# A transformer block on one core: the first turn begun with 22 of its score maxima made instead of 32

**Trace summary.** How to read it: one execution, slowest core, us unless ns; L and a number is a source line. 1 busy time by engine, 2 the same in 40 slices (tenths; PEclk the granted TensorE clock), 3 DMA queues, 4 the chain that set the end, 5 groups by cost and what they waited for, 6 DMA issues and landing times.

```text
span 656.1 us, 10736 instructions
## 1 busy us (share of the span) xinstructions
PE 597.8 (91%) x3118; PEld 326.8 (50%) x3119; DVE 369.2 (56%) x860; ACT 254.6 (39%) x519; POOL 218.3 (33%) x284
## 2 busy tenths in 40 slices
PE   4989999999999999999999999987988889896981
PEld 3443242333333333333343566576967777785571
DVE  6385767776785567964763595343333333332483
ACT  3215456647655365532765301223332332233100
POOL 6100000000207202083128623515555554655332
PEclk9968999999999699996999999999899997998997
DMA  6250171004013130121002396244434544430591
GB/s 208 47 187 16 33 207 41 7 17 105 6 30 107 40 96 13 34 89 42 2 1 90 131 379 166 83 130 128 129 121 138 143 121 138 125 92 16 202 373 65
DMA packets 42343, 67.18 MB, mean 102 GB/s; under 512 B 9291, under 2 KB 32212, under 8 KB 41948
## 3 DMA queue, kind: packets, MB, share of 16 engines
q1 hardware_dynamic: 30208, 45.62, 23.7%
q0 software_dynamic: 7680, 16.87, 7.4%
q10 hardware_dynamic: 4416, 4.20, 1.9%
HBM read 38.93 MB, written 27.51 MB: 101 GB/s over the span
## 4 chain that ended last, share of the span: by engine, by line
PE 69%; DVE 7%; issue 7%; DMA 4%; SPq 4%; another core or an unknown queue 3%; POOL 3%; ACT 2%; ACTq 0%; DVEq 0%; POOLq 0%
PE ps L863 21%; PE ps L876 9%; PE ps L1089 6%; PE ps L1110 5%; PE ps L812 5%; PE ps L960 4%; PE ps L834 3%; DMA dispatched<-h_odd,slot_i 3%; DVE max_q L1201 3%; PE ps L889 3%; PE ps L821 3%; PE ps L1075 2%; SPq L439 2%; POOL dispatched L525 2%
## 5 line engine op out<-in xcount | busy, mean ns | idle before, releaser
L1201 DVE TENSOR_REDUCE max_q<-ps 128x1 f32<-128x512 f32 x256 | 164.0, 685 | 88.0 <-PE ps L834 76.7
L691 ACT ACTIVATE probs<-ps 128x512 f32<-128x512 f32 x256 | 138.2, 596 | 120.4 <-PE ps L863 104.5
L834 PE MATMUL ps<-k_rows,q_rows 31*128 31x512 f32 x512 | 156.5, 685 | 3.0 <-issue 1.5
L863 PE MATMUL ps<-q_rows,k_rows 32*128 32x512 f32 x512 | 153.9, 654 | 1.8 <-DVE max_q L1201 0.9
L545 POOL DMA_INDIRECT results<-y_sb,dest x96 | 94.6, 985 | 96.6 <-ACT y_sb L740 72.9
L863 PEld LDWEIGHTS ps<-q_rows,k_rows 32*128 32x128 f32 x512 | 45.0, 187 | 77.6 <-ACT probs L691 49.9
L1089 PE MATMUL ps<-up_sb,oT 128*128 x384 | 75.5, 341 | 6.8 <-DVE oT L1565 5.0
L876 PE MATMUL ps<-probs,v_ext 128*32 128x512 f32 x512 | 69.6, 616 | 1.1 <-ACT probs L691 1.1
L1089 PEld LDWEIGHTS ps<-up_sb,oT 128*128 128x128 f32 x384 | 63.8, 197 | 10.1 <-issue 9.7
L1110 PE MATMUL ps<-down_sb,e_hidT 96*128 x192 | 54.9, 411 | 5.4 <-issue 4.0
L1565 DVE COPY oT<-ps 128x512 f32<-128x512 f32 x48 | 32.9, 688 | 47.0 <-PE ps L1075 26.1
(11 more groups left out here) (180 smaller groups left out, 706.5 us busy)
## 6 DMA issues: line engine op xcount, KB each, us to landing
xe<-dispatched SPq DMA_DIRECT2D x96, 129.0 KB
up_sb<-results SPq DMA_DIRECT2D x16, 512.0 KB, 7.5
up_sb<-in_up SPq DMA_DIRECT2D x2, 3072.0 KB, 15.6
dispatched<-pad_rows SPq DMA_DIRECT2D x33, 129.0 KB, 4.1
down_sb<-in_down SPq DMA_DIRECT2D x1, 3072.0 KB, 32.0
x<-in_x ACTq DMA_DIRECT2D x4, 512.0 KB, 4.9
q_rows<-qk_raw SPq DMA_DIRECT2D x64, 32.0 KB, 1.9
k_rows<-qk_raw SPq DMA_DIRECT2D x64, 32.0 KB, 1.9
```

What stands on the lines that cost most here:

```text
L691: act.activation(probs[:, u % 8, :], ps[:, st_bank(t.b, g, u), :], ACT.Exp).then_inc(exp_done, 1)
L834: pe.matmul(ps[:, banks[u % len(banks)], :], q_rows[32 * i:32 * i + ONE, b % 2, g, qt * P:(qt + 1) * P], k_rows[32 * i:32 * i + ONE, b % 2 ...
L863: pe.matmul(ps[:, st_bank(b, g, n), :], k_rows[32 * i:32 * i + 32, b % 2, g, kt * P:(kt + 1) * P], q_rows[32 * i:32 * i + 32, b % 2, g, :] ...
L1201: dve.tensor_reduce(max_q[:, g % 2, qt, i:i + 1], ps[:, banks[(16 * g + n) % len(banks)], :], AXX, ALU.max).then_inc(max_done, 1)
```

**Timings so far.**

| | before |
|---|---|
| median of 3 runs | 653.93 us |
| profiled execution, its own time | 657.85 us |
| its span | 656.1 us |
| TensorE matmul busy | 597.8 us (91%) |
| VectorE busy | 369.2 us (56%) |
| ScalarE busy | 254.6 us (39%) |
| mean granted TensorE clock | 0.947 |
| `score_max` (L1201), 256 maxima | 164.0 us, 685 ns each |
| first turn, by its first matmul and that of the second turn | 49.18 to 127.83 us |

**Computes.**

```python
mod = (_silu(L0_c) @ L0_wmod).reshape(4, 6, 1, -1)
sa, ca, ga, sb, cb, gb = (mod[:, n] for n in range(6))
h = _layernorm(x) * (1 + ca) + sa
xq, xk, xv = (h @ wq.T, h @ wk.T, h @ wv.T)          # each as (sample, 512, 16 heads, 16)
scores = einsum('bqhd,bkhd->bhqk', xq, xk)
probs = softmax(scores)
x = x + ga * (einsum('bhqk,bkhd->bqhd', probs, xv) @ wo.T)
h = _layernorm(x) * (1 + cb) + sb
x = x + gb * (shared_expert(h) + sum over the 4 chosen experts)
```

**Change tried.** Before the first turn 6 instead of 16 scores of the second group are made, so 22 scores and maxima in all. The other ten are spread over the first turn: at ten of its 32 places three scores are made in place of two. They go into three PSUM banks where they had five. The maxima of the first turn are transposed at places 6, 12, 19 and 26 (before: 0, 8, 16 and 24), and TensorE enters the turn after 16 maxima instead of 32. The other turns keep their order.

```diff
--- before.py
+++ after.py
@@ -57,8 +57,8 @@
 
     LEAD = ("TP0", "TP1", "QK0", "QK1", "QK2", "QK3", "V0", "V1", "MAX3")
 
-    FIRST = {"MAX0": 0, "TP0": 1, "TP1": 3, "QK0": 5, "QK1": 7, "MAX1": 8, "MOD0": 9, "MOD1": 11, "V0": (13, 15),
-             "MAX2": 16, "MODT": 17, "QK2": (19, 21), "QK3": 23, "MAX3": 24, "V1": (27, 29), "NT0": 30, "NT1": 31}
+    FIRST = {"TP0": 1, "TP1": 3, "QK0": 5, "MAX0": 6, "QK1": 7, "MOD0": 9, "MOD1": 11, "MAX1": 12, "V0": (13, 15),
+             "MODT": 17, "MAX2": 19, "QK2": (19, 21), "QK3": 23, "MAX3": 26, "V1": (27, 29), "NT0": 30, "NT1": 31}
 
     MIDDLE = {"MAX0": 0, "QK0": 1, "WO0": 3, "WO1": 5, "MAX1": 8, "QK1": 9, "V0": (11, 13), "HT0": 14, "HT1": 15,
               "MAX2": 16, "LOG": 17, "QK2": (19, 21), "QK3": 23, "MAX3": 24, "RANK": 25, "V1": (27, 29), "NT0": 30, "NT1": 31}
@@ -292,6 +292,7 @@
         PAIRS = MT // 2
         WO_G_AT = (18, 20, 22, 26)
         ONE = P // G - 1
+        AHEAD = 22
 
         def apart(eng):
 
@@ -323,6 +324,17 @@
         def h2_columns(s, k):
 
             return h2T[:, s, k, :] if s < B - 1 else h2T_late[:, k, :]
+
+        def scores_at(t, place):
+
+
+            if t.mod:
+                ahead = range(AHEAD + 2 * place + (32 - AHEAD) * place // 32, AHEAD + 2 * place + 2 + (32 - AHEAD) * (place + 1) // 32)
+            elif place < 16 or t.pre:
+                ahead = range(32 + 2 * place, 34 + 2 * place)
+            else:
+                ahead = ()
+            return [(t.b + u // 64, u // 16 % NG, u % 16) for u in ahead]
 
         def st_bank(b, g, n):
 
@@ -656,8 +668,9 @@
 
             def between(t, place):
 
-                if t.att and place % 8 == 0 and (place < 24 or t.pre):
-                    negate_max(t, place // 8)
+                for g in range(NG):
+                    if t.at(f"MAX{g}", place):
+                        negate_max(t, g)
                 for k in range(KD):
                     if t.at(f"TP{k}", place):
                         to_hT(t, f"TP{k}", t.b + 1)
@@ -968,8 +981,9 @@
                         values(t.b, g, place // 2 % 4 - 1)
                     elif g or t.post:
                         values(t.b if g else t.b - 1, (g - 1) % NG, TJ - 1)
-                if place % 8 == 0 and (g < 3 or t.pre):
-                    turn_max(t, g)
+                for m in range(NG):
+                    if t.at(f"MAX{m}", place):
+                        turn_max(t, m)
                 for k in range(KD):
                     if t.at(f"TP{k}", place):
                         tokens_to_columns(t, f"TP{k}", t.b + 1)
@@ -1005,12 +1019,8 @@
                     for u in range(0, 16, step):
                         for n in range(u, u + step):
                             scoreT(t.b, g, n)
-                        if step == 2:
-                            for n in (u, u + 1):
-                                if g < 2:
-                                    score(t.b, g + 2, n)
-                                else:
-                                    score(t.b + 1, g - 2, n)
+                        for bgn in scores_at(t, 8 * g + u // 2):
+                            score(*bgn)
                         for n in range(u, u + step, 2):
                             between(t, 8 * g + n // 2)
 
@@ -1044,10 +1054,10 @@
                 if n in (3, 7):
                     project_v(lead, n // 4)
             turn_max(lead, 3)
-            for n in range(16):
-                score(0, 1, n, SC + ST[0:2])
-
-            pe.wait_ge(max_done, 32)
+            for n in range(AHEAD - 16):
+                score(0, 1, n)
+
+            pe.wait_ge(max_done, 16)
             pe.wait_ge(ones_ld, 16)
             turn(turns[0])
             pe.wait_ge(sh_ld, 48)
@@ -1500,14 +1510,10 @@
                         weights_end(t)
 
             def turn(t):
-                for g in range(NG):
-                    for u in range(16):
-                        if g < 2:
-                            score_max(t.b, g + 2, u)
-                        elif t.pre:
-                            score_max(t.b + 1, g - 2, u)
-                        if u % 2:
-                            between(t, 8 * g + u // 2)
+                for place in range(32):
+                    for bgn in scores_at(t, place):
+                        score_max(*bgn)
+                    between(t, place)
 
             def finish(t):
 
@@ -1551,8 +1557,8 @@
             for n in range(16):
                 score_max(0, 0, n, SC + ST[0:2])
             minus_mean_over_deviation(TJ, NT, 2)
-            for n in range(16):
-                score_max(0, 1, n, SC + ST[0:2])
+            for n in range(AHEAD - 16):
+                score_max(0, 1, n)
             for t in turns:
                 turn(t)
             finish(fin)
```

**Predicted.** VectorE's sixteen maxima were taken to set the pace ahead of the first turn, TensorE inside it. From 653.9 us, 5 us for the earlier start came off and 27 us for shared rows were added: 676 us, range 663 to 687 us.

**Outcome.** The edit cost 3.7% of the run time.

The changed kernel is slower: the ratio to the kernel before is 1.0373 (95% interval 1.0303 to 1.0443), which on 654.42 us (the median of ten executions of the kernel before) is 24 us. The median of all ten executions is 689.79 us (677.41 to 696.06), 35 us more than before; the ratio gives less because it rests on the two executions in which TensorE's mean granted clock was highest (0.947) and leaves out the eight at 0.923 to 0.935. The profiled execution took 684.36 us, with a span of 682.6 us.

The account below looks back on a forecast made before the run.

Parts of the forecast that it names:

- Price of a place that shares rows: First turn, 28 of 32 places: two scores on one row group run in turn, 0.85 to 1.07 us more each, 24 to 30 us together.
- Earlier start: Ahead of the first turn: six maxima and the first group's transfers end near 44 us, so the turn begins about 5 us earlier.
- The clock: First places of the first turn: sharing rows costs more there, as the clock is 0.57; no separate size given.
- Rivals: First turn: same-row scores overlap or use the next place's free rows, leaving only the 5 us gain, 649 us; chance faster 0.15.
- The sum: Whole kernel: 653.9 - 5 + 27 = 676 us, with later turns untouched and moving by as much.

**Why the prediction was right in direction and mechanism, and where its terms missed.**

The main cause of the loss is that the change puts scores and transposed scores on the same groups of 32 TensorE rows. A score fills only a quarter of the array; the kernel before ran two `score` and two `scoreT` at every place (one of the 32 steps of a turn) on four different groups. Which group a score uses follows from its number modulo 4, so beginning the turn ten scores earlier shifted the groups, and at 28 of 32 places two matmuls had to use one group in turn. The prediction said this and counted the 28 places. With the heads of the scores reordered so that 11 places share, and nothing else of the change touched, the ratio to the kernel before fell from 1.0373 to 1.0175; with shared rows put alone into the kernel before it was 1.0809; with the transposes moved as in the change, but all 32 scores made ahead and no shared rows, it was 1.0049.

- **Price of a place that shares rows** (predicted 0.85 to 1.07 us more, 24 to 30 us in all): mis-sized a little. A place took 1.91 us against 1.07, so 0.84 more, or 28 x 0.84 = 24 us; the first turn, the attention of the first sample, grew by 21 us in terms of full clock (length times mean granted clock: 111.95 x 0.87 = 97.4 against 78.44 x 0.97 = 76.1). That part of the 24 us filled stalls fits two places of the kernel before, which already took 1.99 and 1.94 us (from 76.04 and 81.90 us) because scores waited for VectorE's maxima (0.6 us each); how the rest divides was not measured. The Trainium skill, TensorEngine Tiling (Array Packing), section Key Properties, says that different tiles of the array can run matmuls in parallel. The trace agrees for different rows (four matmuls in 1.07 us), and for the same rows shows the second pair starting 0.96 us after the first. The Trainium skill, TensorE: Matmul & The Clock Gate, section Why this matters for your kernels, ascribes the gain of small matmuls to their concurrency on distinct row groups. Here part of that gain was lost at 28 places.
- **Earlier start** (predicted 5 us): 3.0 us. VectorE was done with the last six of the 22 maxima at 44.3 us, 0.7 us behind the forecast, but the transfers of the first group's maxima, which the prediction took as landed when their issue ended at 43.6 us, released TensorE only at 46.19 us, 5.7 us after their first issue. The same transfers for the next group took 3.3 us with the DMA engines 2% busy; here the engines were 91% busy from 40 to 50 us, with the weights of later stages among what they moved. That this load is the reason fits both numbers, but no run took it away.
- **The clock** (predicted only as "the first places pay more"): this was the term that was missed, as the sum has nothing for it. In the first turn 27 us ran at 1.2 GHz (14.31 us from its start and 13 us from 109 us) where before it was 4.4 us; length times one minus the mean clock gives 14.6 against 2.4 us, so 12 us of the loss. Sharing can bring this about by itself: put alone into the kernel before, it left the first turn at a mean clock of 0.71 (0.97 without it), with TensorE busy without a break. But it is not the only thing that does: with the transposes moved, all 32 scores made ahead and no shared rows, the first turn lost 6.0 us to the clock, so some 4 of the 12 us came without sharing in that run. What decides it stays open.
- **Rivals.** That matmuls on the same rows might overlap, or run into the next place's free rows, for 649 us, did not come about: places that shared rows took 1.91 us, and nearly every place is followed by work on all 128 rows.
- **The sum.** In the profiled executions: -3.0 (start) +21 (shared rows and short waits) +12 (clock) = +30 us at the end of the first turn, of which 4 came back behind it (524 against 528 us). These 4 may be scatter: the profiled execution of the kernel before, at 657.85 us, was 3.4 us above its median. By the ratio the kernel takes 654.42 x 1.0373 = 679 us. That the forecast of 676 lies so near is partly luck: it was 12 us short by the clock and 2 by the start, but 6 us too high in the rows' price (27 against 21), and it did not have the 4 us behind the turn. The median of all executions, 689.79 us, and eight of the ten lie above the range of 663 to 687, and the clock is what lifts them: span times mean clock is 640 to 644 us in every execution of the changed kernel, however long, and 619 to 626 us for the kernel before.

What the change was able to win was small in any case. With 24 scores made ahead and rows kept apart the turn began 2.8 us earlier, and the kernel was still slower (1.0105), as at two places six scores in a row then ran at VectorE's pace through three PSUM banks (4.23 us a place), the moved transposes brought waits, and the clock took 6.3 us (2.4 before).

**What to carry to other kernels.**

When small matmuls share the array by rows, their positions are part of the schedule: before the order or the lead of one stream is changed, write down for each place which row groups all streams use, and keep the shift a multiple of the number of groups or reorder the heads. A place ends with its fullest group, so one collision costs as much as two. And a lead that is taken out of the prologue is worth only what the next wait leaves of it; here a transfer that landed 2.6 us later than assumed took back 2 of 5 us.

**What the runs showed of the hardware that was not expected.**

- TensorE's granted clock can stay at the lower level, and fall to it, while the profile shows TensorE busy without a break; with rows shared at 28 or all 32 places it did so for longest. In the kernel before, the low clock of the prologue ended 4.4 us after the first turn began; with 11 places sharing rows, 10.5 us after; with 28, 14.3 us after; with all 32 sharing, 44 us after, and there it fell again from 127.7 to 162 us. Sharing was not needed for it: with no shared place and the transposes moved it lasted 12.0 us, and with 24 scores made ahead, before the first shared place, 9.4 us.
- Over the executions of the comparisons the mean clock was 0.952 to 0.960 for the kernel before (0.947 in its profiled execution), 0.937 to 0.960 with no shared place and the transposes moved, 0.953 to 0.958 with two shared places, 0.940 to 0.953 with 11, 0.923 to 0.947 with 28, and 0.903 to 0.923 with 32. What rule the chip follows there was not tried.
- The falls within the first turn came behind the same sixteen small matmuls (about 1.9 us together). In the changed kernel the clock fell at 108.5 us, 1.3 us behind them, and a stall of TensorE for VectorE (0.88 us) came only after that; with 32 shared places 1.4 us behind them, without any stall; with 11 shared places 2.1 us behind, after a stall of 0.95 us; with 24 made ahead right behind them, with rows apart there. In the kernel before (at 93 us) and with the transposes moved and all 32 made ahead (at 100 us) the same sixteen were not followed by a fall.
